# A new engine order up to the gather in a fused attention and mixture-of-experts kernel

**Profiler page.** The page is one execution under the profiler, slowest core; times in us unless marked ns, Lnnn a source line. Parts: engine busy times, 40 slices in busy tenths (PEclk is TensorE's granted clock), DMA queues, the critical chain, the costliest instruction groups (busy, mean ns, idle before and its releaser), DMA issues.

```text
span 316.4 us, 3732 instructions
## 1 busy us (share of the span) xinstructions
PE 249.0 (79%) x1277; PEld 191.6 (61%) x1277; DVE 190.6 (60%) x446; ACT 133.5 (42%) x282; POOL 105.6 (33%) x103
## 2 busy tenths in 40 slices
PE   1796953997799929977939999527999999999940
PEld 1544322573477618845828878416997887987820
DVE  0357997548835896868795778622454845846200
ACT  0556661447172526345202113502376665665320
POOL 5025402002000200222872013181366866862550
PEclk9998895899799977999987999955999999999995
DMA  5992000700480049095080506279247897844632
GB/s 141 320 396 84 2 0 0 267 0 0 177 289 1 0 154 310 2 179 219 4 133 0 201 0 97 40 235 247 76 57 253 147 288 212 177 99 54 75 40 36
DMA packets 23025, 39.63 MB, mean 125 GB/s; under 512 B 3132, under 2 KB 5308, under 8 KB 23008
## 3 DMA queue, kind: packets, MB, share of 16 engines
q1 hardware_dynamic: 14992, 26.28, 23.4%
q0 software_dynamic: 6096, 12.57, 22.9%
q10 hardware_dynamic: 1920, 0.56, 0.7%
HBM read 22.64 MB, written 16.77 MB: 125 GB/s over the span
## 4 chain that ended last, share of the span: by engine, by line
PE 45%; DVE 29%; ACT 8%; issue 6%; DVEq 4%; DMA 2%; ACTq 2%; POOL 2%; POOLq 0%
PE bank L321 25%; PE bank L316 7%; PE bank L354 4%; DVEq L1013 4%; PE bank L512 4%; DVE hit L1219 3%; DVE prob L1040 2%; DVE prob L1046 2%; DMA xg_tail<-h_rows,tok 2%; ACT yr L847 2%; PE bank L385 2%; DVE xs L1057 2%; DVE bnh L1063 2%; DVE bnx L1018 1%; DVE h L1077 1%
## 5 line engine op out<-in xcount | busy, mean ns | idle before, releaser
L1002 POOL DMA_INDIRECT out<-yr,tok x21 | 36.1, 1718 | 31.0 <-ACT yr L847 26.7
L910 POOL TENSOR_TENSOR rh<-vh,mhalf 128x4 f32<-128x4 f32 x4 | 4.0, 1008 | 88.6 <-DVE vh L1068 88.6
L321 PE MATMUL bank<-hT_hi,w1s_hi 128*128 128x512 f32 x64 | 27.7, 433 | 0.0
L321 PE MATMUL bank<-hT_lo,w1s_hi 128*128 128x512 f32 x64 | 26.0, 407 | 0.0
L321 PE MATMUL bank<-hT_hi,w1s_lo 128*128 128x512 f32 x64 | 26.0, 406 | 0.0
L648 ACT ACTIVATE gT_hi<-gf 128x292 fp32r<-128x292 f32 (+1 forms) x22 | 11.3, 514 | 34.6 <-DVE gf L1098 22.2
L979 POOL DMA_INDIRECT xg<-h_rows,tok x14 | 16.5, 1176 | 18.5 <-issue 12.4
L321 PE MATMUL bank<-hgT_hi,w1r_hi 128*128 128x292 f32 x64 | 20.3, 317 | 1.5 <-DVE hgT_lo L1317 1.5
L321 PE MATMUL bank<-w2s_hi,gT_hi 128*128 128x512 f32 (+1 forms) x50 | 20.3, 406 | 0.0
L847 ACT ACTIVATE yr<-bank,wslot 128x512 f32<-128x512 f32 (+1 forms) x21 | 14.0, 686 | 13.7 <-PE bank L321 13.7
L321 PE MATMUL bank<-hgT_lo,w1r_hi 128*128 128x292 f32 x64 | 19.8, 309 | 0.0
(11 more groups left out here) (183 smaller groups left out, 675.1 us busy)
## 6 DMA issues: line engine op xcount, KB each, us to landing
w_raw<-in_L_ffn_routed_w SPq DMA_DIRECT2D x7, 1024.0 KB
xs<-in_x SPq DMA_DIRECT2D x4, 1024.0 KB, 13.7
h_rows<-h SPq DMA_DIRECT2D x4, 1024.0 KB, 6.0
out<-xs SPq DMA_DIRECT2D x4, 1024.0 KB, 8.0
out<-ys POOLq DMA_DIRECT2D x8, 512.0 KB, 7.0
w_raw<-in_L_ffn_routed_w SPq DMA_DIRECT2D x7, 512.0 KB
ctxb<-in_ctx SPq DMA_DIRECT2D x4, 256.0 KB, 7.5
w_raw<-in_L_ffn_shared_w SPq DMA_DIRECT2D x1, 1024.0 KB
```

The source lines that it names most:

```text
L321: last = nc.tensor.matmul(out_ap, w, m, start=first and n == 0, stop=final and n == len(todo) - 1)
L1002: g_.indirect_dma_start(rows, index(e, g), yr[e % 2][0:GSZ[g], g, :], None, bounds_check=T - 1, compute_op=ALU.add).then_inc(scat[e % 2], 16)
```

**Old kernel.**

| | us |
|---|---|
| median of three executions (316.46 to 317.56) | 317.17 |
| the profiled execution | 318.24 |
| its span, first to last instruction | 316.4 |
| busy: TensorE, VectorE, ScalarE, GpSimd | 249.0, 190.6, 133.5, 105.6 |
| first scores of batch 0, 1, 2, 3 start at | 20.95, 37.08, 70.25, 103.07 |
| last logits added (`z` of batch 3) | 142.59 |
| first count of a digit starts | 149.81 |
| `tok` there | 202.95 |
| first expert's rows all gathered | 214.36 |

**Task.**

```python
# attention; p is the layer norm of x
kv = ctx @ W_k.T + b_k
sim = ((p @ kv) @ kv.T) * 512 ** -0.5
sim = (sim - mean) * rsqrt(var + 1e-6) * ln_gamma + ln_beta
x = x + tanh(g_xattn) * softmax(sim)
# experts; h is the layer norm of the new x
ffn = lambda v, w1, w2: (x1 * silu(x2)) @ w2     # x1, x2 are the halves of v @ w1
aff = sigmoid(h @ gate_w + expert_bias)          # 2048 rows, 7 experts
# each row keeps its two best experts; each expert keeps the 292 best of its rows
out = shared_ffn(h); out[sel] += ffn(h[sel], w1[e], w2[e]) * aff[sel, e]
x = x + tanh(g_ffn) * out
```

**Change tried.** Everything up to the gather is put in a new order on TensorE, ScalarE and VectorE, and some work changes its engine or its form.

- Order: the blocks of attention, shared expert and gate are interleaved anew, piece by piece, on the three engines, with banks given out by batch (`FRONT`, `ROWS_BANK`, `UP_BANK`, `DOWN_BANK`, `GATE_BANK`). Three downs and up(2, 1, 0) are ahead of the first count, all other downs between the counts or between the flag products and the slot products.
- Row statistics: the mean of the new x is taken from the mean of the old one (`nmean`: a softmax row sums to one); ScalarE sums the squares (`row_squares`), VectorE makes the variance (`row_variance`), GpSimd the root and a product (`nmr`), ScalarE writes the rows (`row_normal`). `row_stats` and `normalise` go.
- The lower parts of the shared weights and of expert 0's weights are made on VectorE, the latter after `tok`; the copies of expert 1 stand behind the first gathered rows.
- Weights in the stored rows: a row of `h_rows` has 520 values instead of 512. ScalarE makes the weights (`routed_weights`, into `wrow`), SP stores them as 2048 pieces of 32 bytes behind the rows, the gather brings them along, and VectorE takes them out (`take_weights`, two small copies per expert). The slot products carry two values instead of five. `told` is made by ScalarE and VectorE.
- `shared_rows` writes into x's tiles, after x has been stored. All eight `add_to_out` stand ahead of the gathers in GpSimd's list; two were behind the first gather. GpSimd also waits for `st_w` before it gathers.
- Start: five small loads (`gamma_b`, `beta_b`, `gw_raw` twice, `eb`) go from ScalarE's queue to GpSimd's, ScalarE begins with an exponential on a small tile, and x of batch 2 is loaded ahead of the shared weights.

```diff
-NV = 5
+NV = 2
+HW = D + 8
...
-        h_dram = nc.dram_tensor("h_rows", [T, D], F32, kind="Internal").ap()
+        h_dram = nc.dram_tensor("h_rows", [T, HW], F32, kind="Internal").ap()
...
+        DOWN_BANK = ((6, 4, 0, 2), (3, 0, 2, 3), (5, 6, 0, 1), (2, 3, 4, 5))
+        GATE_BANK = (7, 7, 7, 7)
...
+                sp.wait_ge(e_h, TT * b + TT)
+                sp.dma_start(h_rows[b, :, :, 0:D], rows_of(b)[:, :, :]).then_inc(st_h, 16)
...
+            load_x(2)
             load_raw(0, sw1[0], sw2[0])
-            load_x(2)
+            sp.wait_ge(p_ctxT, 1)
+            load_ctx(2)
             load_x(3)
-            for b in (2, 3):
-                sp.wait_ge(p_ctxT, b - 1)
-                load_ctx(b)
+            sp.wait_ge(p_ctxT, 2)
+            load_ctx(3)
...
+            sp.wait_ge(r_w, 1)
+            sp.dma_start(h_dram.rearrange("(t p) d -> p t d", p=P)[:, :, D:HW], wrow[:, :, :]).then_inc(st_w, 16)
...
+            attend(1)
+            pe.wait_ge(e_kvc, 2)
+            pe.wait_ge(ld_x[2], 16)
+            x_cols(2, 0)
+            pe.wait_ge(e_xT, 8)
+            x_cols(2, 1)
+            pe.wait_ge(e_scaled, 4)
+            scores(1)
+            pe.wait_ge(e_ctxT, 3)
+            keys(2)
+            pe.wait_ge(e_outT, 2)
+            x_cols(2, 2)
+            pe.wait_ge(e_xT, 9)
+            keys_back(2)
+            pe.wait_ge(e_xT, 10)
+            x_cols(2, 3)
+            pe.wait_ge(e_kvT, 3)
+            attend(2)
...
+            rows_back(0, 2)
+            pe.wait_ge(e_outT, 3)
+            context(3)
+            pe.wait_ge(e_scaled, 8)
+            scores(2)
+            pe.wait_ge(e_hT, 1)
+            pe.wait_ge(ld_x[3], 16)
+            x_cols(3, 0)
...
+            up(0, 0, 0)
+            pe.wait_ge(e_xT, 15)
+            attend(3)
+            pe.wait_ge(e_kvc, 4)
+            rows_back(1, 0)
+            pe.wait_ge(e_xT, 16)
+            rows_back(1, 1)
+            pe.wait_ge(e_u, 1)
+            rows_back(1, 2)
+            pe.wait_ge(e_outT, 4)
+            rows_back(1, 3)
+            pe.wait_ge(e_scaled, 12)
+            scores(3)
+            pe.wait_ge(e_hT, 5)
+            up(0, 0, 1)
+            pe.wait_ge(e_hT, 6)
+            up(0, 1, 0)
+            pe.wait_ge(e_hT, 7)
+            up(0, 1, 1)
+            pe.wait_ge(e_hT, 8)
+            up(1, 0, 0)
+            pe.wait_ge(e_g, 1)
+            up(1, 0, 1)
...
+            logits(3)
+            pe.wait_ge(e_y, 1)
+            up(2, 0, 1)
+            pe.wait_ge(e_hT, 13)
+            down(0, 2)
+            pe.wait_ge(e_hT, 14)
+            up(2, 1, 0)
+            pe.wait_ge(c_start, 3)
             pe.wait_ge(e_z, 4)
...
+            count(0)
+            pe.wait_ge(e_hT, 15)
+            down(0, 3)
+            pe.wait_ge(e_hT, 16)
+            down(1, 0)
+            count(1)
+            pe.wait_ge(e_y, 2)
+            up(2, 1, 1)
...
+            count(7)
+            pe.wait_ge(e_u, 7)
+            down(2, 0)
+            pe.wait_ge(e_g, 7)
+            down(2, 1)
+            pe.wait_ge(c_start, 4)
+            total_and_prefix()
+            pe.wait_ge(e_y, 6)
+            down(2, 2)
+            pe.wait_ge(e_u, 8)
+            down(2, 3)
+            pe.wait_ge(e_y, 7)
+            down(3, 0)
+            pe.wait_ge(e_y, 8)
+            down(3, 1)
+            pe.wait_ge(e_g, 8)
+            down(3, 2)
+            pe.wait_ge(e_y, 9)
+            down(3, 3)
+            pe.wait_ge(e_y, 10)
+            slot_products()
...
-            act.dma_start(gamma_b[:, :], row(gamma, S)).then_inc(ld_gb, 16)
-            act.dma_start(beta_b[:, :], row(beta, S)).then_inc(ld_gb, 16)
-            act.dma_start(eb[:, :], row(ebias, E)).then_inc(ld_eb, 16)
-            act.wait_ge(c_gw, 1)
-            for at in (0, LO):
-                act.dma_start(gw_raw[:, :, at:at + E], gate_w.rearrange("(k p) e -> p k e", p=P)).then_inc(ld_gw, 16)
+            act.wait_ge(c_start, 1)
+            nc.scalar.activation(warm[:, :], warm[:, :], ACT.Exp)
...
+            def row_normal(b):
+                act.wait_ge(e_rh, b + 1)
+                if 0 < b < NB - 1:
+                    act.wait_ge(p_hT, KD * b)
+                    act.wait_ge(st_h, 16 * b)
+                for t in range(TT):
+                    at = b * TT + t
+                    nc.scalar.activation(rows_of(b)[:, t, :], tile_of(at), ACT.Identity, bias=nmr[:, at:at + 1],
+                                         scale=rh[:, at:at + 1]).then_inc(e_h, 1)
+
+            def row_squares(b, tiles):
+                for t in tiles:
+                    at = b * TT + t
+                    act.wait_ge(e_x1, at + 1)
+                    nc.scalar.activation(junk[:, t, :], tile_of(at), ACT.Square, bias=nmean[:, at:at + 1],
+                                         accum_out=ssx[:, at:at + 1]).then_inc(e_ssx, 1)
...
+                if t == 0:
+                    act.wait_ge(st_x[f], 16)
                 act.wait_ge(p_y, TT * f + t + 1)
-                nc.scalar.activation(ys[i % 2][:, t % 2, :], bank[t][:, :], ACT.Copy, scale=gt[:, 1:2]).then_inc(e_y, 1)
+                nc.scalar.activation(tile_of(f * TT + t), shared_down_bank(f, t)[:, :], ACT.Copy, scale=gt[:, 1:2]).then_inc(e_y, 1)
...
+            def routed_weights():
+                act.wait_ge(e_z, NB)
+                nc.scalar.activation(wt[:, :, :].rearrange("p e t -> p (e t)"), z[:, :, :].rearrange("p e t -> p (e t)"),
+                                     ACT.Tanh, scale=0.5)
+                nc.scalar.drain()
+                act.wait_ge(c_tanh, 2)
+                nc.scalar.activation(wrow[:, :, 0:E].rearrange("p t e -> p e t"), wt[:, :, :], ACT.Identity,
+                                     bias=gt_half[:, 0:1], scale=gt_half[:, 0:1]).then_inc(r_w, 1)
+            def told_rows():
+                act.wait_ge(r_one, 1)
+                told_row = told[:, :, :].rearrange("p (c n) (e t) -> p n c (e t)", n=NV, t=NT)[:, 1, :, :]
+                nc.scalar.activation(told_row, one[:, :, :, :].rearrange("p c e t -> p c (e t)"), ACT.Copy,
+                                     scale=row_f[:, 0:1]).then_inc(r_told, 1)
...
+            squares(0, (0,))
+            upper_shared_w1((0,))
+            squares(0, (1,))
+            upper_shared_w1((1,))
+            squares(0, (2, 3))
+            keys_copy(1)
...
+            squares(1, (0, 1, 2, 3))
+            row_squares(0, (0,))
             keys_copy(2)
-            x_copy(2, 1)
+            row_squares(0, (1, 2, 3))
+            keys_back_copy(2)
             x_copy(2, 2)
-            keys_back_copy(2)
             x_copy(2, 3)
+            row_normal(0)
+            exps(1, (0,))
             out_copy(2)
-            rows_upper(0)
-            exps(1, (0, 1))
+            rows_upper(0, (0, 1))
...
+            row_normal(1)
             out_copy(3)
-            exps(2, (0, 1))
+            rows_upper(1, (0,))
+            exps(2, (0, 1, 2, 3))
+            squares(3, (0, 1))
+            row_squares(2, (0,))
+            rows_upper(1, (1,))
+            row_squares(2, (1,))
+            rows_upper(1, (2,))
+            squares(3, (2, 3))
+            rows_upper(1, (3,))
+            row_squares(2, (2,))
+            gate_upper(0, 0)
+            row_squares(2, (3,))
...
+            upper_expert_w2(0, (0,))
+            upper_expert_w1(0, (0,))
+            told_rows()
+            routed_weights()
+            upper_expert_w1(0, (1, 2))
+            upper_expert_w2(0, (1,))
+            upper_expert_w1(0, (3,))
             gate_upper(3, 1)
-            for f in (2, 3):
-                for t in range(TT):
-                    shared_rows(f, t)
+            shared_rows(1, 3)
...
+            g_.dma_start(gamma_b[:, :], row(gamma, S)).then_inc(ld_gb, 16)
+            g_.dma_start(beta_b[:, :], row(beta, S)).then_inc(ld_gb, 16)
...
+                g_.drain()
+                g_.tensor_tensor(nmr[:, of(b)], nmean[:, of(b)], rh[:, of(b)], ALU.mult).then_inc(e_rh, 1)
...
-            lower_w1(1, w1r[0], range(W1N))
-            lower_w2(1, w2r[0], range(W2N))
             pool.wait_ge(p_x1, 2 * NB)
             for i in range(2):
                 g_.memset(xg_tail[i][:, :], 0.0).then_inc(xg_clear, 1)
+            add_to_out(1, 0)
+            add_to_out(1, 1)
             add_to_out(2, 0)
             add_to_out(2, 1)
+            add_to_out(3, 0)
+            add_to_out(3, 1)
 
             pool.wait_ge(st_h, 16 * NB)
+            pool.wait_ge(st_w, 16)
...
-            add_to_out(3, 0)
-            add_to_out(3, 1)
             gather(1)
...
+            def row_variance(b):
+                dve.wait_ge(e_ssx, TT * b + TT)
+                v.tensor_scalar(vh[:, of(b)], ssx[:, of(b)], 1.0 / D, EPS_LN, ALU.mult, ALU.add).then_inc(e_vh, 1)
...
+            lower_w1(SHARED, (0,))
+            score_variance(0)
+            centre_keys(1)
+            dve.wait_ge(ld_gb, 32)
+            scale_scores(0)
+            negative_logits(0)
+            x_stats(3)
...
```

(103 more changed lines are left out.)

891 lines of the change are left out of this document (404 added, 487 removed).

**Estimate beforehand.** No engine is full, so the stages decide, and the front waits at VectorE. Front -33.4, rounds and slots -5.0, gather +5.0 on the profiled 318.24 give 284.8, forecast 284 against the median; range 274 to 302.

**Effect.** Run time went down by 12.3%.

The changed kernel takes 278.15 us, median of four executions (277.14 to 280.87), against 317.37 (316.46 to 319.46) for the kernel before in the same session: a ratio of 0.877, 95% interval 0.869 to 0.885. That lies inside the range and 5.9 us under the forecast of 284. The profiled execution took 278.39, its span is 276.7.

The account below looks back on a forecast made before the run.

Parts of the forecast that it names:

- The first 21 us: nothing: Start to `scores(0)`: no change, `scores(0)` kept at 20.9 us because the load of x releases TensorE's first transpose.
- 2.5 us earlier: Start: how much earlier `scores(0)` would come if the removed small loads free x.
- The front: `scores(0)` to first count: new order and moved row passes bring the first count from 149.8 to 116.4 us, -33.4.
- the charge of 2 us for a lower clock in batch 2: `scores(2)`: TensorE still idles 3.3 us for the keys, so its next 5 us run at the lower clock, 2 us lost.
- the microsecond charged for the weights queued behind x(2): Front: shared weights queue behind x(2), about 1 MB more; 1 us, first count 116.4 instead of 115.4.
- Prices on ScalarE: Front: `row_squares` 0.71 us each (bounds 0.57 and 0.90), `row_normal` 0.58 in sequence (bounds 0.49 and 0.69).
- The rival that ScalarE becomes the front's bound: Front: `row_squares` wait for `add_attention` while TensorE's copies stand behind them; total 297 us, chance 0.15.
- the 13 us: Front: price of ScalarE becoming the bound, 3.2 us of `add_attention` in each of four batches; chance 0.15.
- Digit rounds and slots: First count to `tok`: 53.1 us to 48.1, -5.0, with 36.8 from first count to flags.
- The gather: `tok` to third landing: queued accumulating stores and the piece store both delay it some 5 us; +5.0 (bounds -2 and +32).
- Routed part: nothing: Routed part to the end: no change; 0.4 us for each of six experts if `take_weights` is not covered.

Follow-up runs that it names:

- start_x: Changed kernel, SP issuing nothing behind the first load of x until it landed, and the gates' tanh behind the first attention copy; 279.66 us.
- before_dve_lower: Kernel before, with only expert 0's six weight subtractions moved from GpSimd to VectorE behind `tok`; 311.84 us against 317.55.
- store_late: Changed kernel, with the store of the 2048 weight pieces issued only when `tok` is known; 282.35 us.
- hold_adds: Changed kernel, expert 2's load held until the third gather landed, four accumulating stores of batches 2 and 3 behind the gathers of experts 0 and 1; 284.07 us.
- downs_late: Changed kernel, last three shared down products behind the slot products, batch 3's two accumulating stores behind the gather of expert 0; 277.52 us.

**Why the prediction was right, and where it was not.**

**The first 21 us: nothing.** Right within what this start varies by. `scores(0)` came 1.3 us late. In start_x the load of x takes 10.38 us though SP issues nothing more until it has landed, so holding back those loads does not bring the "2.5 us earlier" that the prediction left open. What else holds x is not shown.

**The front.** Forecast `scores(1)` to `scores(3)` at 33.0, 49.9, 68.5, first count 116.4; measured 34.82, 49.83, 68.81, 115.79. Behind that agreement stand errors that cancel: +1.3 at the start, +0.5 in batch 0, -1.9 from `scores(1)` to `scores(2)`, +0.4, -0.9 for the rest. The -1.9 is the charge of 2 us for a lower clock in batch 2: TensorE's wait for the keys came out at 2.65 us and the clock did not fall. The last -0.9 is the microsecond charged for the weights queued behind x(2), which is not to be seen.

**Prices on ScalarE.** `row_squares` took 0.72 for the 0.71 forecast. `row_normal` is the mis-sized one: 0.80 each and 2.93 for four, 0.73 in sequence, where I took 0.58 (upper bound 0.69). "ScalarE: Activation LUTs", section "What ACT_TABLE_LOAD costs", of the Trainium skill has about 93 ns for each pointer operand, from which the prediction estimated 0.80 for two; the trace agrees, 803 ns. It cost little: `row_normal(1)`, which `scores(3)` waits for, ended at 66.90 instead of 66.7. The rival that ScalarE becomes the front's bound came true in its place, not in its price. From `scores(1)` to `scores(3)` ScalarE is the fullest engine (32.55 of 33.99 us), where the prediction said that it is not full. But the 13 us did not come, and moving its passes back costs 4 to 10 us. Whether another split of these passes is faster is not tested.

**Digit rounds and slots.** 36.66 us to the flags (forecast 36.8), 10.78 from there to `tok` (forecast 11.3); -5.8 for -5.0. The cause named, GpSimd's subtractions, is shown by before_dve_lower: -7.7 in this stretch, without the other downs that the new list puts here.

**The gather: the step that failed.** +5.0 forecast, +0.46 measured; this is 4.5 of the 6.4 us between the forecast of 284.8 and the profiled 278.39. The piece store was scaled from `gw_raw` in the busiest stage to 23 us; it landed after 3.1, and after 7.7 in store_late, under even the lower bound of 8. The accumulating stores were taken at 7.5 us for two; at the 196 GB/s of the stage from the flags to `tok` two need some 5.3 (an estimate). And what is left of them was added on top of a landing that something else already set. They do hold the first gather (6.1 for 3.7 us). The third, which decides, waits for the load of expert 2: 7.6 us after, 7.0 without the stores, 4.5 at most without the load. Before it was 7.1, with that load issued at 207.34 beside the gather of 207.28; that the load held it there too is argued, as no run of that kernel holds the load back. Two delays that lie beside each other do not add. "DMA: Bandwidth & Descriptors", section "Specifications", of the Trainium skill says that transfers under 512 B are read, modified and written; no run isolates what that cost here, and the 3.1 us leave it little room.

**Routed part: nothing.** 101.61 for 102.00.

**What to carry to other kernels.**

Before a delay is added to a transfer's time, ask which stream sets that time now: a second delay beside it may cost nothing. A stage in which one engine is nearly full and another half idle is the place to shift passes between them; here it paid twice, as the shorter waits also kept TensorE at its upper clock. Before a transfer is moved back in a queue, look for what stands behind it there: four stores put behind a gather, beside a load held back too, held the next gather and made 284.07 us of 275.51.

**What the runs showed of the hardware.**

- A VectorE pass can stand for a whole run of GpSimd subtractions, not for one: 7.20 us for a pass of 0.29, where one subtraction takes about 1.4 (5.51 for four). The two passes before it, with an input in PSUM, were not touched. "SBUF — State Buffer", section "Who interferes with whom", of the Trainium skill has the two engines share a port pair that the one in possession keeps for a whole instruction; here the wait lasted over six of them, one after another. It need not: the two long negation passes of the kernel before (1.75 and 1.74 us) stood beside two subtractions of 1.7 each, and one pass got through after each.
- Accumulating stores of 512 KB fill the DMA engines at about 200 GB/s (196 in the changed kernel from the flags to `tok`, busy share 1.13). One lands after some 8 us there, and after 14.8 beside the weights loads of hold_adds.
- 2048 pieces of 32 bytes landed after 3.1 us, and after 7.7 beside the accumulating stores.
- TensorE's slot products with 42 columns took as long at the lower clock level (0.86 us for 16 at 0.50, downs_late) as at the upper one (0.85 at 1.00). The products with 512 columns behind them took 0.63 us each for 0.39.
